# Projection and attention in one block: the first row maxima between the matmuls of the last four projection slots, and a lead of 12 maxima in place of 24

**Trace summary.** How to read it: one execution, slowest core, us unless ns; L and a number is a source line. 1 busy time by engine, 2 the same in 40 slices (tenths; PEclk the granted TensorE clock), 3 DMA queues, 4 the chain that set the end, 5 groups by cost and what they waited for, 6 DMA issues and landing times. The chain is left out here.

```text
span 1119.3 us, 19996 instructions
## 1 busy us (share of the span) xinstructions
PE 1040.7 (93%) x6366; PEld 643.4 (57%) x6366; DVE 775.1 (69%) x2305; ACT 568.2 (51%) x1186; POOL 284.5 (25%) x518
## 2 busy tenths in 40 slices
PE   5999999999799999078899999999999999999998
PEld 4888878888588787013343444444444434337886
DVE  4777566766556666187888888888888888503464
ACT  3544554433123333005366676777677666773332
POOL 2654984433146566610000000000000000000131
PEclk8999999999899999558899999999999999998999
DMA  8500000000113333644412343443433223000012
GB/s 272 188 1 1 1 2 1 1 1 1 38 38 95 95 84 84 112 94 58 58 28 42 49 59 59 58 58 59 58 53 49 40 44 51 2 1 1 0 66 84
DMA packets 46028, 58.39 MB, mean 52 GB/s; under 512 B 12136, under 2 KB 24808, under 8 KB 45936
## 3 DMA queue, kind: packets, MB, share of 16 engines
q1 hardware_dynamic: 43680, 55.81, 24.4%
q10 hardware_dynamic: 2256, 1.45, 0.9%
HBM read 40.07 MB, written 16.78 MB: 51 GB/s over the span
## 5 line engine op out<-in xcount | busy, mean ns | idle before, releaser
L1563 ACT ACTIVATE att_probs<-att_scores 128x512 f32<-128x512 f32 (+3 forms) x768 | 327.7, 497 | 167.9 <-PE att_scores L1495 155.0
L1619 DVE CUSTOM_DVE_ANT_0 att_ring<-att_ring,att_behind 128x128 f32<-128x128 f32 (+3 forms) x512 | 247.7, 502 | 55.0 <-PE att_ring L1467 37.0
L1467 PE MATMUL att_ring<-att_k_rows,att_q_rows 96*128 96x512 bf16 (+3 forms) x768 | 231.5, 344 | 40.0 <-DMA att_k_rows<-k_parts 32.0
L1491 PE MATMUL att_scores<-att_q_rows,att_k_rows 99*128 99x512 bf16 (+3 forms) x768 | 225.0, 331 | 8.2 <-DMA att_q_rows<-att_neg_turned 3.7
L1623 DVE TENSOR_REDUCE att_part_max<-att_ring 128x1 f32<-128x512 f32 x256 | 176.0, 687 | 7.4 <-PE att_ring L1467 5.8
L1467 PEld LDWEIGHTS att_ring<-att_k_rows,att_q_rows 96*128 96x128 bf16 x768 | 66.0, 98 | 197.2 <-DVE att_part_max L1619 80.8
L1506 PE MATMUL att_o<-att_probs,att_v_rows 128*32 128x512 f32 (+3 forms) x1536 | 160.4, 497 | 0.0
L1588 POOL COPY att_v_rows<-v_then_o 128x512 f32<-128x512 f32 x16 | 9.8, 613 | 454.1 <-PE att_o L1506 454.1
L1491 PEld LDWEIGHTS att_scores<-att_q_rows,att_k_rows 99*128 99x128 bf16 x768 | 73.7, 98 | 76.8 <-ACT att_probs L1563 44.3
L1495 PE MATMUL att_scores<-att_ident_b,att_causal 128*128 128x128 bf16 x512 | 108.0, 220 | 0.0
L298 PE MATMUL ffn_y_bank<-w_hi,ffn_xt_lo 128*128 128x512 f32 x192 | 82.9, 432 | 1.3 <-DVE x L532 0.4
(11 more groups left out here) (174 smaller groups left out, 1856.4 us busy)
## 6 DMA issues: line engine op xcount, KB each, us to landing
att_q_rows<-q_parts SPq DMA_DIRECT2D x96, 128.0 KB, 4.5
att_k_rows<-k_parts SPq DMA_DIRECT2D x90, 128.0 KB, 7.0
q_parts<-qkv_parts SPq DMA_DIRECT2D x48, 128.0 KB, 2.3
k_parts<-qkv_parts SPq DMA_DIRECT2D x48, 128.0 KB, 2.3
x<-in_L_attn_data SPq DMA_DIRECT2D x4, 1024.0 KB, 12.6
out<-x SPq DMA_DIRECT2D x16, 256.0 KB, 2.0
raw<-in_L_ffn_W_base SPq DMA_DIRECT2D x1, 1024.0 KB, 7.7
raw_mask<-in_L_attn_mask SPq DMA_DIRECT2D x1, 1024.0 KB, 8.0
```

The lines of the kernel that those rows point to most:

```text
L1467: nc.tensor.matmul(bank[:, 0:w], q_rows[buf][0:ROWS, h, i * P:(i + 1) * P], k_rows[buf][0:ROWS, h, half * D:half * D + w], start=True, sto ...
L1491: last = nc.tensor.matmul(bank[:, 0:z - a], k_rows[buf][0:ROWS + 3, h, j * P:(j + 1) * P], q_rows[buf][0:ROWS + 3, h, a:z], start=True, st ...
L1563: nc.scalar.activation(probs[j % 2][:, h, a:z], scores[n % NBANK][:, 0:z - a], ACT.Exp, scale=float(HD) ** -0.5).then_inc(exped, 1)
L1619: nc.vector.tensor_tensor_reduce(out=bank[:, 0:w], in0=bank[:, 0:w], in1=behind[:, D - w:D], scale=1.0, scalar=NEG, op0=ALU.add, op1=ALU.m ...
```

**Timings so far.**

- median of 3 runs: 1121.35 us (1121.02 to 1121.64)
- profiled execution: 1121.15 us, span 1119.3 us
- TensorE (PE) busy: 1040.7 us, 93%
- VectorE (DVE) busy: 775.1 us, 69%
- ScalarE (ACT) busy: 568.2 us, 51%
- GpSimd (POOL) busy: 284.5 us, 25%

**Reference program.**

```python
q = rotary((ln(x) @ wq).reshape(b, s, 32, 16)); k = rotary((ln(x) @ wk).reshape(b, s, 32, 16))
v = (ln(x) @ wv).reshape(b, s, 32, 16)
scores = where(causal, einsum('bqhd,bkhd->bhqk', q, k) / sqrt(16), min)
x = x + einsum('bhqk,bkhd->bqhd', softmax(scores), v).reshape(b, s, 512) @ wo
```

**Patch.** The two functions become one block with one address map. In the projection's last four slots each second matmul, from the 9th of a slot (the 13th in the first of them), is followed by one unit of group 0's maxima, and VectorE takes those maxima between the rotation products. The loops are unrolled, and work that the last loop round did for a round after it is no longer issued. The stores of the next-to-last slot, the load of the negated maxima, the loads of group 2 and the stores of the last slot stand in this order in one DMA queue; the last slot's rotation finishes inside group 0 of the attention. The lead is 12 units in place of 24. The weights of the last sublayer go to DRAM and come back during attention, so that the buffers fit.

```diff
+        OPEN = TILES - SUPER
-        HU = NU // 2
+        LEAD = 12
+        OPENING = {OPEN: range(0, 12), OPEN + 1: range(12, 26), OPEN + 2: range(26, 40), OPEN + 3: range(40, NU)}
...
-                plan += [("max", u, 1) for u in UNITS[0 if is_first(G) else HU:]]
-                after_next = UNITS[:HU] if not isinstance(G, int) or G + 2 <= last else []
+                plan += [("max", u, 1) for u in UNITS[0 if is_first(G) else LEAD:]]
+                after_next = UNITS[:LEAD] if G + 2 <= last else []
...
         @block.sync
+            for N in range(SLOTS):
+                store(N)
+            all_stored(SLOTS)
+            load(0)
+            for N in range(SLOTS, OPEN):
+                store(N)
+            sp.wait_ge(pair_ready, OPEN)
+            load(1)
+            for N in range(OPEN, LAST):
+                store(N)
+            sp.wait_ge(ring_done, NU + 1)
+            load_max(0)
+            sp.wait_ge(pair_ready, TILES)
+            load(2)
+            store(LAST)
+            sp.wait_ge(products, TILES)
+            sp.dma_start(wo[:], g.wo_in).then_inc(wo_loaded, 16)
+            for G in range(GROUPS):
+                if 1 <= G < GROUPS - 2:
+                    sp.wait_ge(scored, G * NK)
+                    load(G + 2)
                 if not is_last(G):
                     sp.wait_ge(ring_done, turned(G))
+                    load_max(G + 1)
...
         @block.tensor
+            for N in range(TILES):
+                if N + SUPER < TILES:
+                    turn(N + SUPER)
+                units = list(OPENING.get(N, ()))
+                first = 3 * KC if N == OPEN else 8
+                for m, _ in enumerate(itertools.chain(project_v(N), project_pair(N))):
+                    if units and m >= first and (m - first) % 2 == 0:
+                        n = units.pop(0)
+                        if n == 0:
+                            pe.wait_ge(lo_ready, TILES)
+                            pe.wait_ge(v_copied, OPEN - 1)
+                            pe.wait_ge(rows_loaded[0], LOADS)
+                        max_unit(UNITS[n], 0, n, ring[n % NBANK], 0)
+                    if N == LAST and m == 9 * KC - 2:
+                        pe.wait_ge(ready, 1)
+                        turn_max(0, NU, ring[NU % NBANK], 1)
...
         @block.vector
+                units = list(OPENING.get(N, ()))
+                for n in units[:6]:
+                    maximum(UNITS[n], 0, n, ring[n % NBANK])
+                if N:
+                    rest_of(N - 1)
+                for n in units[6:]:
+                    maximum(UNITS[n], 0, n, ring[n % NBANK])
+                if N == LAST:
+                    for k in range(4):
+                        negate_step(k, 0, NU)
+                    take_turned(0, NU, ring[NU % NBANK])
+                multiply(N)
```

More of the change, by code:

```diff
@@ L1248, with qkv_and_attention @@
 NEG = -3.0e38
-def attention(nc, g):
+def qkv_and_attention(nc, g):
+    SUPER = 4
+    TOK = SUPER * P
+    HALF = S // P // SUPER
+    AHEAD = SUPER + 2
+    SLOTS = SUPER * HALF
+    PAIRS = [("q", 0), ("q", 1), ("k", 0), ("k", 1)]
+    STORES = 6 * 16
+    LAST = TILES - 1
     NBUF = 3
@@ L1275, in attention @@
-        ident_b = sb("ident_b", [P, P], BF16)
-        causal = sb("causal", [P, P], BF16)
-        behind = sb("behind", [P, D])
-        scores = [ctx.enter_context(nc.psum_tensor(f"att_scores{i}", [P, D], F32)) for i in range(NBANK)]
-        ring = [ctx.enter_context(nc.psum_tensor(f"att_ring{i}", [P, D], F32)) for i in range(NBANK)]
-        o_bank = [ctx.enter_context(nc.psum_tensor(f"att_o{i}", [P, D], F32)) for i in range(2)]
-        ready, wo_loaded, wo_hi_ready, wo_split = (sem(n) for n in ("constants", "wo_loaded", "wo_hi_ready", "wo_split"))
+        w_hi, w_lo = g.qkv_hi, g.qkv_lo
@@ new lines, in qkv_and_attention @@
+        xt_hi = [at(f"xt_hi{u}", 48 + 16 * u, [P, KC, TOK], F32R) for u in range(HALF)]
+        xt_lo = [at(f"xt_lo{u}", 56 + 16 * u, [P, KC, TOK], F32R) for u in range(HALF)]
+        cos = at("cos", 80, [P, S])
+        sin = at("sin", 84, [P, S])
+        xn = [at(f"xn{p}", 88 + 2 * p, [P, D]) for p in range(2)]
+        prod = [at(f"prod{p}", 92 + 8 * p, [P, 4, TOK]) for p in range(2)]
+        parts = [at(f"parts{p}", 108 + 6 * p, [P, 2, 3, TOK], BF16) for p in range(2)]
+        ROWS_AT = (120, 48, 0)
@@ new lines, in qkv_and_attention @@
+        q_rows = [at(f"q_rows{i}", ROWS_AT[i], [P, GH, S], BF16) for i in range(NBUF)]
+        k_rows = [at(f"k_rows{i}", ROWS_AT[i] + 8, [P, GH, S], BF16) for i in range(NBUF)]
+        probs = [at(f"probs{i}", 16 + 16 * i, [P, GH, S]) for i in range(2)]
+        v_rows = [at(f"v_rows{i}", 64 + 4 * i, [P, QT, GH, 32]) for i in range(NBUF)]
+        o_t = at("o_t", 76, [P, S])
+        wo = at("wo", 80, [P, KC, D])
+        g.w_hi[OUT_PROJ], g.w_lo[OUT_PROJ] = at("w_hi_out", 88, [P, KC, D], F32R), at("w_lo_out", 96, [P, KC, D], F32R)
@@ new lines, in qkv_and_attention @@
+        g.w_hi[BIN_FFN], g.w_lo[BIN_FFN] = at("w_hi_bin", 104, [P, KC, D], F32R), at("w_lo_bin", 112, [P, KC, D], F32R)
+        behind = at("behind", 136, [P, D])
+        part_max = at("part_max", 138, [P, GH, QT, 2])
+        row_max = at("row_max", 138.25, [P, GH * QT])
+        neg_rest = at("neg_rest", 138.5, [P, 2, GH * QT])
+        neg_parts = at("neg_parts", 138.75, [P, 3, GH * QT], BF16)
+        neg_turned = at("neg_turned", 139, [3 * GH * QT, P], BF16)
+        ident_b = at("ident_b", 139.25, [P, P], BF16)
@@ new lines, in qkv_and_attention @@
+        causal = at("causal", 139.5, [P, P], BF16)
+        inv_sum = at("inv_sum", 139.75, [P, 2, QT // 2 * GH])
+        stats = [at(f"stats{i}", 140 + i / 32, [P, 6]) for i in range(4)]
+        mean_var = [at(f"mean_var{i}", 140.125 + i / 32, [P, 2]) for i in range(4)]
+        var_eps = [at(f"var_eps{p}", 140.25 + p / 32, [P, 1]) for p in range(2)]
+        rstd = [at(f"rstd{p}", 140.3125 + p / 32, [P, 1]) for p in range(2)]
+        neg_half = at("neg_half", 140.375, [P, 1])
+        eps = at("eps", 140.40625, [P, 1])
@@ new lines, in qkv_and_attention @@
+        bank = [ctx.enter_context(nc.psum_tensor(f"att_bank{i}", [P, D], F32)) for i in range(8)]
+        xt_bank = [bank[p][:].rearrange("p (c n) -> p c n", c=KC) for p in range(2)]
+        pair_bank = [[bank[4 + 2 * p + e] for e in range(2)] for p in range(2)]
+        ring, scores, o_bank = bank[0:3], bank[4:7], [bank[3], bank[7]]
+        tables_loaded = sem("tables")
+        mv_ready, rstd_ready, xn_ready, xt_ready, hi_ready, lo_ready, v_projected, v_copied = (sem(n) for n in (
+            "mv_ready", "rstd_ready", "xn_ready", "xt_ready", "hi_ready", "lo_ready", "v_projected", "v_copied"))
@@ L1283, in attention @@
+        pair_ready, products, rotated, high, rest, middle, low = (sem(n) for n in (
+            "pair_ready", "products", "rotated", "high", "rest", "middle", "low"))
+        stored = [sem(f"stored{p}") for p in range(2)]
+        ready, wo_loaded, wo_hi_ready, bin_loaded = (sem(n) for n in ("constants", "wo_loaded", "wo_hi_ready", "bin_loaded"))
         rows_loaded = [sem(f"rows_loaded{i}") for i in range(NBUF)]
@@ L1338, in outputs_turned, with ring_base @@
             return ring_base(G) + (0 if is_last(G) else MAX_FIRST) + 2
+        RING_BASE = list(itertools.accumulate((len(ring_plan(G)) for G in range(GROUPS)), initial=NU + 1))
+        def ring_base(G):
+            return RING_BASE[G]
         def ring_bank(G, n):
-            return ring[((ring_base(0) if is_first(G) else ring_base(1)) + n) % NBANK]
+            return ring[(ring_base(G) + n) % NBANK]
         LATENCY, PER_UNIT, O_WORK, O_AFTER, TURN_AFTER = 160, 70, 700, 1000, 800
@@ L1405, in woven @@
             return out
-        def turns(eng, turn):
-            for G in range(GROUPS):
-                turn(G, G % NBUF, G // NBUF)
-        def is_last(G):
-            return isinstance(G, int) and G == GROUPS - 1
-        def is_first(G):
-            return isinstance(G, int) and G == 0
         def after(buf, cycle):
@@ new lines, in _, with store @@
+            sp.dma_start(sin[:], g.sin_in).then_inc(tables_loaded, 16)
+            def store(N):
+                b, n = divmod(N, SLOTS)
+                p, u, (which, half) = N % 2, n // SUPER, PAIRS[n % SUPER]
+                sp.wait_ge(low, N + 1)
+                rows = g.scratch[which].rearrange("c (h e f) t -> e c h f t", e=2, f=8)
+                for e in range(2):
+                    for c in range(3):
+                        dst = rows[e, c, half * 16:(half + 1) * 16, :, b * S + u * TOK:b * S + (u + 1) * TOK]
+                        sp.dma_start(dst, parts[p][:, e, c, :]).then_inc(stored[p], 16)
@@ new lines, in all_stored, with load, load_max @@
+            def all_stored(slots):
+                for p in range(2):
+                    sp.wait_ge(stored[p], slots // 2 * STORES)
+            def load(G):
+                load_rows(sp, "q", G, G % NBUF)
```

(180 more changed lines are left out.)

379 lines of the change are left out of this document (82 added, 297 removed).

**After the run.** Change in run time: -4.3%.

The changed kernel takes 1072.78 us, the median of 4 runs (1071.95 to 1073.66), where the kernel before took 1121.37 us. The ratio is 0.9567, with a 95% interval of 0.955 to 0.9584: 48.6 us faster. The profiled execution took 1071.95 us, with a span of 1069.7 us.

What follows compares the result with a forecast made beforehand. TensorE was taken to set the pace in projection and attention, but to lose it between them, with VectorE bounding the maxima. The gain, 62 - 10 - 6 = 46 us, gave 1075 us, range 1064 to 1086 us.

Steps and rivals of the forecast that it cites:

- 32 us of waiting go with the early load: Between projection and scores: loading group 0 while the second batch is projected removes 32 us of waiting.
- The 26.6 us of maxima move into the slots: Last four projection slots: they take in 26.6 us of maxima and stretch by about 10 us in sum, VectorE being loaded.
- 6 us stay behind the last projection matmul: Gap before the first score: 6 us remain for the maxima's way to the q rows and queueing behind slot 14's stores.
- For the lead, nothing was counted: Attention: a lead of 12 shortens group 0, which held 72 units, and lengthens group 14; counted as nothing.
- The feared wait of 3.6 us: Attention, within the slower case: TensorE waits 3.6 us for late negated maxima in each of 14 groups.
- that other-side case: Group waits of 3.6 us in 14 groups plus slots stretched by 40 us give 1130 us; slower had chance 0.02.
- the sum: Projection to scores: 62 us less 10 of slot stretch and 6 of remaining gap, 46 us gained.

**Why the prediction was right.**

The main cause is the 62.2 us between TensorE's last projection matmul and its first score, in which it waited 32.0 us for rows on their way through DRAM and then went at the pace of VectorE's maxima. After the change 5.7 us of them are left. Undoing the parts one after the other prices them: with the maxima put back behind the slots the kernel took 1085.4 us, 12.6 us more than the changed kernel's 1072.8 us; with the loads of the first rows put back behind all stores as well, 1112.7 us, another 27.3 us. The early load is the larger part. Some 9 us between that kernel and the 1121.4 us of the kernel before belong to neither; 5.5 us of them lie in the attention, where a dropped instruction, told below, is the cause that is shown.

*32 us of waiting go with the early load.* Right in kind and nearly in size: the step was 27.3 us, because the maxima can't begin at once even with their rows there: with only the weaving undone the first one began 3.2 us after the last projection matmul, behind the last slot's four products on VectorE. That the wait belonged to the round trip (split, stores and loads) and not to the end of the block is shown by the kernel that did the round trip late inside one block: TensorE stood 32.1 us, as long as before.

*The 26.6 us of maxima move into the slots and stretch these by about 10 us, because VectorE gets 12 to 14 of them per slot.* The size was near, the reason was not. The four slots went from 35.0 to 46.2 us, 11.2 us. With the maxima alone put back behind them they took 32.8 us, so the units stretch them by 13.4 us, and 2.2 us came back that the forecast hadn't counted: the slots lost work that the loop's last round did for a next one, such as transposes (15 rows in the trace). TensorE's own matmuls for the maxima make most of the 13.4 us: it was busy for 43.1 us with them and for 32.8 us without, 10.3 us more. It stood still for only 3.1 us, 0.8 us of them until VectorE had freed a bank and 2.3 us until the maxima were negated. VectorE was busy for 42.1 of the 46.2 us, close to its limit, but it did not set the length. So the forecast came within 1.2 us in part by luck. Behind the slots the maxima cost 26.3 us of gap and woven 13.4 us of slots; the difference, 12.9 us in the traces and 12.6 us in the medians, is what the weaving gives.

*6 us stay behind the last projection matmul, by the place in the queue.* It measured 5.7 us. With the load of the negated maxima put ahead of slot 14's stores the idle time fell from 5.74 to 2.64 us, so the queue made 3.1 us of it.

*For the lead, nothing was counted, group 0 shorter and group 14 longer.* The sum was right (1072.89 us with 24, 1072.78 us with 12), its parts were not all seen: with 12 in place of 24 the first two groups are 7.7 us shorter, group 14 is 1.7 us longer, and each of the twelve steady groups (2 to 13) is 0.44 us longer, 5.3 us in sum, for a reason that stays open. So the nothing that was counted came out of parts that cancel, which is luck. The feared wait of 3.6 us for late maxima in each group didn't come; the steady group of the changed kernel, at 30.68 us, is no longer than the 30.79 us of the kernel before. The sum of that other-side case was wrong as well: 14 waits of 3.6 us and slots stretched by 40 in place of 10 us, on top of 1075 us, make about 1155 us and not 1130 us.

*What the sum left out.* It ran to 46 us and 48.6 us were measured. What it covers, the gap and the four slots, gave 56.5 - 11.2 = 45.3 us in the traces; the other 4.3 us of their 49.6 us lie where nothing was counted. Two of the missing terms were tested, and they go opposite ways. The change drops a semaphore increment that VectorE issued ahead of each of 32 diagonal maxima in a group; taken out of the kernel before by itself, it shortened the attention by 6.7 us. And the merged block begins with a 3.5 us memset on GpSimd, ahead of the first inverse deviation, which kept TensorE from its first transpose for 2.7 us; moved behind the first tiles, it no longer did, and the kernel took 1069.3 us, though in its trace groups 0 and 1 took 3.6 us longer and the end 2.4 us less, so how the one makes the other isn't shown in full. Both stood in the whole diff. Of the 6.7 us the attention kept 5.4 us: the lead adds 0.7 us of gain, and group 0 takes some back, at 34.7 us in the changed kernel with a lead of 24 where it took 31.7 us in the kernel before without the increment. The last slot's split, now inside group 0, is the likely reason: in the kernel that finished it ahead of the attention, with a lead of 12, group 0 took 32.4 us, and 33.8 us in the one that had it inside and ran its maxima behind the slots too.

*The clock is not the main cause.* Between projection and scores the granted clock was 0.53, near the lower of TensorE's two levels (1.2 GHz of 2.4), and in the four woven slots it is 1.00. But with the maxima put back behind the slots, at a clock of 0.54, VectorE was busy for 27.4 of 28 us, so it set their pace there and not the clock. Behind the first score the clock does move a few us: with the lead of 12 group 1 took 35.4 us at a granted clock of 1.00 (the changed kernel), 36.9 us at 0.95 (the maxima put back) and 38.0 us at 0.91 (the loads put back as well). What share it has in the 5.2 us by which groups 0 and 1 got shorter no run tells.

**What to carry to other kernels.**

Look for the places where the engine that sets the pace stands still for tens of microseconds, and ask which data it waits for were ready long before: here the first half's rows could be loaded while the second half was still projected, and that alone gave more than weaving the work behind it. Woven work is not free under a busy engine: here the engine that sets the pace paid 10.3 us for its own share of it, and the weaving gave 12.6 us because behind the slots the same work took 26.3 us at the second engine's pace. Add up both engines' time in the slots first. After merging stages, look at what now stands ahead in each in-order queue: a load behind six stores cost 3.1 us, a memset behind which the first tile waited 2.7 us.

**What the runs showed of the hardware.**

A VectorE instruction that GpSimd held up. Negating 32 maxima takes 0.18 us in the kernel before and in both kernels whose maxima run behind the slots. In the changed kernel the same instruction has GpSimd's split of slot 14 beside it (timeline):

```profile
455.09 2.12 POOL L1488 TENSOR_TENSOR att_parts<-att_prod,att_parts 128x1024 bf16<-128x1024 f32 x1 [3.50 <-ACT att_parts L1429]
455.23 0.22 DVE L1596 TENSOR_REDUCE att_row_max<-att_part_max 128x32 f32<-128x64 f32 x1
455.49 1.76 DVE L1597 TENSOR_SCALAR att_neg_parts<-att_row_max 128x32 bf16<-128x32 f32 x1
457.28 0.19 DVE L1600 SCALAR_TENSOR_TENSOR att_neg_rest<-att_row_max,att_neg_parts 128x32 f32<-128x32 f32 x1
```

It began while GpSimd's instruction ran and ended at 457.25 us, 0.04 us after that one; the reduction ahead of it, under the same GpSimd instruction, took its usual 0.22 us. With the lead at 24, with the load moved ahead of the stores and with the memset moved it took 1.76 to 1.77 us in the same place. The Trainium skill, page "SBUF — State Buffer", section "Who interferes with whom", states that VectorE and GpSimd share a pair of ports that one of them holds for a whole instruction, that a tensor_scalar can need the pair, and that a tensor_reduce never does; the trace agrees in both. No run moved GpSimd's instruction away, so the cause is argued from the ends of the two rows. It probably cost the changed kernel little, since the load of the maxima then waited behind the stores until 461.03 us anyway.

A semaphore increment as an instruction of its own has a median of 21 ns on VectorE's queue in the kernel before; 32 of them make 0.7 us in a group, and taking them out made a steady group 0.5 us shorter (30.8 to 30.3 us), although TensorE was busy for 30.45 of its 30.79 us. A busy share of 99% on one engine did not mean that the other engine's time was free.
